# A graph kernel: keep flags and turned one-hot made by VectorE compares of spread destinations instead of by TensorE products

## What was changed

The keep flags are no longer prepared ahead and spread by TensorE. The destinations of two groups at a time are read from DRAM to 96 partitions (pass 1, with the one before) or 64 partitions (pass 2) by broadcast loads that ScalarE issues, and VectorE compares them: neighbour with neighbour for the keep flags, and with each partition's node number for the turned one-hot `stC`. TensorE's four keep products and four products that turned `S` go; `fill` issues two products of the identity with itself a group in pass 1 and three in pass 2, whose result nothing reads. ScalarE's copies of both results go, and ScalarE also issues the loads of edge attributes that SyncE issued before.

```diff
+        small = sb("small", [P, 2 * NG])
+        row_no = sb("row_no", [W, 1])
...
-        small = keep[:, :, :].rearrange("p g j -> p (g j)").bitcast(F32)
+        slots = small[0:W, 400:400 + NG]
+        near = flat[0:D, NG * J:NG * J + 2 * (2 * GE + 4)].rearrange("p (b c) -> p b c", b=2).bitcast(I32)
+        near2 = flat[0:W, 6592:6592 + 4 * GE].rearrange("p (b c) -> p b c", b=2).bitcast(I32)
...
+        def load_ends_pair(eng, i, r, before):
+
+            b, first = r // 2 % 2, (i * R + r) * GE
+            many = TAIL if isinstance(i, int) and i * R + r == FULL else 2 * GE
+            to = near if before else near2
+            eng.dma_start(to[:, b, 0:many + 1] if before else to[:, b, 0:many],
+                          dst[bass.ds(first - before, many + before)].rearrange("(a c) -> a c", a=1)
+                          .to_broadcast([D if before else W, many + before])).then_inc(s_row[b], 16)
+
+        def row_done(i, r, whole):
+
+            return landed(i, r, 16) + whole[r // 2 % 2]
+
+        ea_v = edge_attr[0:FULL * GE, :].rearrange("(g p j) c -> p g (j c)", p=P, j=J)
+
+        def load_pair(eng, i, r):
+            eng.dma_start(ea[:, r % R:r % R + 2, :, :].rearrange("p g j c -> p g (j c)"),
+                          ea_v[:, bass.ds(i * R + r, 2), :]).then_inc(s_ea[r % R // 2], 16)
...
+            sp.wait_ge(s_rel, 1)
+            sp.dma_start(near[:, 0, 0:1], dst[0:1].rearrange("(a c) -> a c", a=1).to_broadcast([D, 1])).then_inc(s_row[0], 16)
+            sp.dma_start(near[:, 0, 1:2 * GE + 1], dst[0:2 * GE].rearrange("(a c) -> a c", a=1).to_broadcast([D, 2 * GE])
+                         ).then_inc(s_row[0], 16)
+            load_ends_pair(sp, 0, 2, 1)
...
-            def body(i, steps):
-                for k in steps:
-                    if k % 2 == 0 and not (isinstance(i, int) and i * R + k < R):
-                        sp.wait_ge(s_T, freed(i, k + 1, R))
-                        load_pair(i, k)
...
+            def tile(n, which):
+                sp.wait_ge(s_number[which], n * 16 + (NUMBERED[which] + 16))
+                sp.sem_inc(s_tick, 1)
+                sp.wait_ge(s_spliced[which], n * BODY + SPLICED[which])
+                sp.sem_inc(s_tick, 1)
+                fetch_rows(sp, SP, side_row2, which, 0, P, kv_table, side2, s_fetched2)
 
             sp.wait_ge(s_kvtab, 16 * (NK + 1))
-            body(0, range(SPAN))
-            with sp.Fori(1, T0 // BODY) as n:
-                body(n * BODY, range(SPAN))
-            for i in range(T0 // BODY * BODY, FULL // R):
-                if i < BODIES * BODY:
-                    first = i % BODY * R
-                    body(i - i % BODY, range(first, first + R))
-                else:
-                    for r in (0, 2):
-                        sp.wait_ge(s_T, freed(i, r + 1, R))
-                        load_pair(i, r)
-                if i >= T0 + 5 and (i - T0) % 2 == 0:
-                    pair = (i - T0 - 6) // 2
-                    store_rows(pair * 8, pair * 8 + 8)
-
-
-            sp.wait_ge(s_T, freed(FULL // R, 1, R))
-            load_pair(FULL // R, 0)
-            e0, whole = FULL * GE, TAIL // J
-            sp.wait_ge(s_T, freed(FULL // R, 2, R))
-            sp.dma_start(ea[0:whole, 2, :, :].rearrange("p j c -> p (j c)"),
-                         edge_attr[e0:e0 + whole * J, :].rearrange("(p j) c -> p (j c)", j=J)).then_inc(s_single, 16)
-            sp.wait_ge(s_single, 32)
-            sp.dma_start(ea[whole:whole + 1, 2, 0:TAIL % J, :].rearrange("p j c -> p (j c)"),
-                         edge_attr[e0 + whole * J:E, :].rearrange("(a j) c -> a (j c)", a=1)).then_inc(s_ea[1], 16)
-
+            load_ends_pair(sp, 0, 0, 0)
+            load_ends_pair(sp, 0, 2, 0)
+            with sp.Fori(0, BODIES - 1) as n:
+                tile(n, 0)
+                fetch_number(sp, side_row2, 0, n * SPAN + (SPAN + SPAN // 2 - 1), s_number)
+                tile(n, 1)
+                fetch_number(sp, side_row2, 1, n * SPAN + (2 * SPAN - 1), s_number)
...
                     act.wait_ge(s_xe, ready(i, r))
-                    act.wait_ge(s_scan, freed(i, r, 2))
-                    act.copy(xeC[0:D, r % 2, :], bank[0][0:D, :])
-                    act.copy(keepC[:, r % 2, :], bank[1][0:D, :]).then_inc(s_xec, 1)
+                    act.wait_ge(s_hpT, freed(i, r, 2))
+                    act.copy(xeC[0:D, r % 2, :], bank[0][0:D, :]).then_inc(s_xec, 1)
+
+                def next_ends(r):
+                    g = i * R + r if isinstance(i, int) else R
+                    if r % 2 == 0 and 2 <= g <= FULL - 2:
+                        act.wait_ge(s_keep, ready(i, r - 1))
+                        load_ends_pair(act, i, r + 2, 1)
...
-                    act.wait_ge(s_T, ready(i, r))
-                    act.copy(stC[:, r % 2, :], bank[1][0:W, :]).then_inc(s_tc, 1)
+
+                def next_loads(r):
+                    g = i * R + r if isinstance(i, int) else R
+                    if r % 2 == 0 and 2 <= g <= FULL - 2:
+                        act.wait_ge(s_tc, ready(i, r - 1))
+                        load_ends_pair(act, i, r + 2, 0)
+                        act.wait_ge(s_Te, ready(i, r - 1))
+                        if g < FULL - 2:
+                            load_pair(act, i, r + 2)
...
-            step(dve.tensor_tensor(keep[:, :, :], tmpE[:, :, :], before, ALU.is_equal))
+            dve.wait_ge(s_iden, 7)
+            step(dve.tensor_scalar(slots, baseB[0:W, :], row_no[:, 0:1], 0.0, ALU.add, ALU.add))
...
+                def same_node(r):
+                    at = r % 2 * GE
+                    dve.wait_ge(s_row[r // 2 % 2], row_done(i, r, (16, 0)))
+                    dve.wait_ge(s_scan, freed(i, r, 2))
+                    pair = near[:, r // 2 % 2, :]
+                    dve.tensor_tensor(keepC[:, r % 2, :], pair[:, at + 1:at + 1 + GE], pair[:, at:at + GE],
+                                      ALU.is_equal).then_inc(s_keep, 1)
...
+                def turned_one_hot(r):
+                    at = r % 2 * GE
+                    dve.wait_ge(s_row[r // 2 % 2], row_done(i, r, (16 * TURNS + 16, 16 * TURNS)))
+                    dve.wait_ge(s_EQ, freed(i, r, 2))
+                    dve.tensor_scalar(stC[:, r % 2, :], near2[:, r // 2 % 2, at:at + GE],
+                                      slots[:, bass.ds(i * R + r, 1)], 1.0, ALU.is_equal, ALU.mult).then_inc(s_tc, 1)
...
                     if live(r):
+                        turned_one_hot(r)
                         queries(r)
...
+            def fill(times):
+
+                for _ in range(times):
+                    pe.matmul(bank[1][:, 0:P], ident[:, :], ident[:, :], start=True, stop=True)
...
-                        pe.matmul(bank[0][0:D, j:GE:J], xg[:, r % R, j, 0:D], ident[:, :], start=True, stop=True)
-                    for j in range(J):
-                        last = pe.matmul(bank[1][0:D, j:GE:J],
-                                         keep[:, bass.ds(i * R + r, 1), j].to_broadcast([P, D]), identb[:, :],
-                                         start=True, stop=True)
+                        last = pe.matmul(bank[0][0:D, j:GE:J], xg[:, r % R, j, 0:D], ident[:, :], start=True, stop=True)
                     last.then_inc(s_xe, 1)
+                    fill(2)
...
-                    pe.wait_ge(s_tc, freed(i, r, 1))
-                    pe.sem_inc(s_tick, 1)
-                    pe.wait_ge(s_S2, ready(i, r))
-                    pe.sem_inc(s_tick, 1)
-                    for j in range(J):
-                        last = pe.matmul(bank[1][0:W, j * P:(j + 1) * P], S[:, r % R, j, :], ident[:, :], start=True,
-                                         stop=True)
-                    last.then_inc(s_T, 1)
+                    fill(3)
...
-                        last = pe.matmul(bank[4 + b][:, j * D:(j + 1) * D], stC[:, b, j * P:(j + 1) * P],
+                        last = pe.matmul(bank[4 + b][:, j * D:(j + 1) * D], stC[:, b, j:GE:J],
```

More of the change, by code:

```diff
@@ L66 @@
 BODIES = TURNS // BODY
+LONG = (4, 10, 16, 22)
 NUMBERED = (BODIES * 16, BODIES * 16, (BODIES - 1) * 16)
@@ L96, in build @@
         rel = sb("rel", [P, NG, 2, J])
-        keep = sb("keep", [P, NG, J], BF16)
+        small = sb("small", [P, 2 * NG])
+        row_no = sb("row_no", [W, 1])
         base_i = sb("base_i", [1, NG], I32)
@@ L124, in build @@
         ident = sb("ident", [P, P])
-        identb = sb("identb", [P, P], BF16)
         first_row = sb("first_row", [P, P])
@@ L221, in build @@
         s_x1T, s_x1c, s_kv, s_kvD, s_kvA = sem("s_x1T"), sem("s_x1c"), sem("s_kv"), sem("s_kvD"), sem("s_kvA")
-        s_idx2, s_S2, s_T, s_tc, s_EQ = sem("s_idx2"), sem("s_S2"), sem("s_T"), sem("s_tc"), sem("s_EQ")
+        s_idx2, s_S2, s_tc, s_EQ = sem("s_idx2"), sem("s_S2"), sem("s_tc"), sem("s_EQ")
+        s_keep, s_row = sem("s_keep"), [sem("s_row0"), sem("s_row1")]
         s_p1, s_p2, s_p3, s_clip, s_exp = sem("s_p1"), sem("s_p2"), sem("s_p3"), sem("s_clip"), sem("s_exp")
@@ L231, in build @@
```

(78 more changed lines are left out.)

## The computation

```python
# layer 1, x1 = layernorm(x + layer1)
agg_sum = segment_sum(x[src], dst)
h_mean = agg_sum / maximum(deg, 1)[:, None]
out1 = batch_norm(x @ W_self1 + h_mean @ W_neigh1)
hp = relu(x @ W_pool + b_pool)
h_max = where(deg > 0, segment_max(hp[src], dst), 0)
out2 = batch_norm(x @ W_self2 + h_max @ W_neigh2)
layer1 = leaky_relu(out1 + out2)
# layer 2, out = layernorm(x1 + layer2)
E = edge_attr @ We + be
score = exp(clip(sum(K[src] * Q[dst] / sqrt(12) * E, head), -5, 5))
layer2 = segment_sum(V[src] * score, dst) / (segment_sum(score, dst) + 1e-6)
```

## Where the time went without the edit

| | |
|---|---|
| median of three runs | 4147.66 us (4146.75 to 4153.65) |
| profiled execution, its own time | 4143.35 us |
| its span | 4141.6 us |
| TensorE busy | 3824.6 us (92%) |
| GpSimd busy | 3019.7 us (73%) |
| VectorE busy | 2289.2 us (55%) |
| ScalarE busy | 1495.4 us (36%) |
| mean granted TensorE clock | 0.949 |

### Profiler output for the unedited kernel

How to read it: one execution, slowest core, us unless ns; L and a number is a source line. 1 busy time by engine, 2 the same in 40 slices (tenths; PEclk the granted TensorE clock), 3 DMA queues, 4 the chain that set the end, 5 groups by cost and what they waited for, 6 DMA issues and landing times.

```text
span 4141.6 us, 125732 instructions
## 1 busy us (share of the span) xinstructions
PE 3824.6 (92%) x30300; PEld 3326.7 (80%) x30300; DVE 2289.2 (55%) x5932; ACT 1495.4 (36%) x4259; POOL 3019.7 (73%) x3185
## 2 busy tenths in 40 slices
PE   7989998999899899899799999999999999999998
PEld 6777787787787787787688888888888888888887
DVE  6555555555455455555645555555555555555676
ACT  3333333333333333333433333333333333333344
POOL 7777777777777777777367777677777777777776
PEclk9999999999999999999799999999999999999999
DMA  3222222222222212221144444444444444444444
GB/s 95 42 42 43 43 43 42 43 43 42 43 42 43 43 42 42 43 42 41 52 113 118 122 118 115 113 115 119 119 120 118 115 115 119 118 115 117 119 131 110
DMA packets 227529, 337.67 MB, mean 82 GB/s; under 512 B 89357, under 2 KB 175672, under 8 KB 226824
## 3 DMA queue, kind: packets, MB, share of 16 engines
q0 software_dynamic: 126688, 233.82, 23.1%
q1 hardware_dynamic: 95736, 96.07, 7.8%
q10 hardware_dynamic: 4400, 0.55, 0.1%
HBM read 322.97 MB, written 7.22 MB: 80 GB/s over the span
## 4 chain that ended last, share of the span: by engine, by line
SPq 30%; PE 29%; issue 21%; POOL 12%; DMA 4%; DVE 2%; ACTq 1%; ACT 1%; DVEq 0%; POOLq 0%
SPq L296 19%; POOL kvg L567 11%; SPq L292 9%; PE bank L1358 6%; PE bank L1369 5%; PE bank L1401 4%; PE bank L1418 4%; PE bank L1360 3%; DMA kvg<-in_x_dram,idx 2%; PE bank L1410 2%; SPq L437 2%; PE bank L1519 1%; PE bank L1538 1%; PE bank L1555 1%; PE bank L1528 1%
## 5 line engine op out<-in xcount | busy, mean ns | idle before, releaser
L567 POOL DMA_INDIRECT kvg<-kv_table,idx x1588 | 1503.6, 947 | 549.3 <-issue 418.1
L567 POOL DMA_INDIRECT kvg<-in_x_dram,idx x1577 | 1493.9, 947 | 497.4 <-issue 458.0
L898 DVE TENSOR_TENSOR_SCAN scan<-keepC,scan,bank 96x512 f32<-96x512 bf16 x403 | 514.1, 1276 | 457.0 <-PE bank L1369 425.0
L1358 PE MATMUL bank<-ident,kvg 128*96 128x128 f32 x3224 | 455.3, 287 | 147.7 <-DMA kvg<-in_x_dram,idx 67.3
L1188 DVE COPY qwin<-bank 64x96 f32<-64x96 f32 x403 | 100.6, 250 | 805.8 <-PE bank L1555 678.9
L1418 PEld LDWEIGHTS bank<-S,scanE 128*96 128x96 f32 x3224 | 339.0, 168 | 249.7 <-issue 239.2
L1358 PEld LDWEIGHTS bank<-ident,kvg 128*96 128x96 f32 x3224 | 393.9, 174 | 174.1 <-DMA kvg<-in_x_dram,idx 86.5
L654 ACT COPY scanE<-bank 128x384 f32<-128x384 f32 x403 | 192.7, 478 | 855.1 <-PE bank L1410 687.2
L1519 PE MATMUL bank<-ident,S 128*64 128x128 f32 x3224 | 469.7, 292 | 13.7 <-DVE S L881 13.5
L1538 PE MATMUL bank<-qwin,scan 64*128 64x96 f32 x3224 | 464.7, 285 | 0.0
L1369 PE MATMUL bank<-eaC,w_pool 97*96 97x512 f32 x806 | 447.8, 638 | 0.0
(11 more groups left out here) (172 smaller groups left out, 5193.6 us busy)
## 6 DMA issues: line engine op xcount, KB each, us to landing
ea<-in_edge_attr_dram SPq DMA_DIRECT2D x201, 384.0 KB
msg<-in_x_dram SPq DMA_DIRECT2D x3072, 0.4 KB
scanE<-kv_table SPq DMA_DIRECT2D x3072, 0.8 KB
kvg<-kv_table,idx POOLq DMA_INDIRECT x1588
kvg<-in_x_dram,idx POOLq DMA_INDIRECT x1577
msg<-in_x_dram ACTq DMA_DIRECT2D x1408, 0.4 KB
kv_table<-stage SPq DMA_DIRECT2D x6, 672.0 KB, 3.8
xN<-in_x_dram SPq DMA_DIRECT2D x6, 336.0 KB, 3.2
```

The source lines that it names most:

```text
L567: pool.indirect_dma_start(out=to[:, q, j, :], out_offset=None, in_=table, in_offset=bass.IndirectOffsetOnAxis(ap=idx[:, q, j:j + 1], axis= ...
L898: dve.tensor_tensor_scan(out=scan[:, r % 2, :], data0=keepC[:, r % 2, :], data1=bank[2 + r % 2][0:D, :], initial=scan[:, (r + 1) % 2, GE - ...
L1358: pe.matmul(bank[0][0:D, j:GE:J], xg[:, r % R, j, 0:D], ident[:, :], start=True, stop=True)
```

## Timing with the edit

The kernel now needs 24.1% more time.

| | before | changed |
|---|---|---|
| median | 4147.97 us (4146.75 to 4153.65) | 5141.82 us (5132.69 to 5145.32) |
| ratio | | 1.2406 (95% interval 1.2388 to 1.2425) |
| span of the profiled execution | 4141.6 us | 5143.2 us |
| mean granted TensorE clock | 0.949 | 0.768 |

The kernel became slower by 24%. GpSimd's own timeline says in which pass. Two pairs of lines, before first: its first addition of the node stage, and its first gather of pass 2 (start us, us, engine, line, operation; in brackets the idle time before and its releaser).

A forecast was written before the change was run, and what follows sets the result against it. GpSimd's gathers were taken to bound both passes. From 4,141.6 us, 27 us won in pass 2 and 3 us in pass 1, less some 7 us of new waits, net 23 us: predicted 4,125 us, range 4,088 to 4,172 us.

The forecast's parts named there:

- GpSimd's gathers set the pace of both passes: Both passes: gather groups busy 2,997.5 us plus plain gaps of 876.1 us make 3,874 of the 4,141.6 us.
- The ceiling of 58 us: GpSimd's waits beyond plain gaps: 49 us for messages in pass 2, 9 us for sums in pass 1, the most winnable.
- TensorE's step in pass 2: Pass 2, TensorE's work on one group: predicted to shrink by 0.3 us.
- Fewer products in pass 2: Pass 2, TensorE: turning the one-hot, 1.17 us a group, gives way to three products, about 0.87 us.
- In pass 1 two unused products for the four keep products: Pass 1, TensorE: keep products of 0.64 us a group give way to two of 0.28 us, nearly nothing.
- the 3 us to be won there: Pass 1: quicker catch-up after TensorE's slow stretches was to return 3 us of GpSimd's waits.
- VectorE's compares were put off the path: One new compare per pass; in pass 2 VectorE idles 2.0 us a group before the query copy, which follows the compare.
- The case named as the strongest against the forecast: Pass 2: VectorE's compare or extra loads delay gathers 0.25 us a group, 100 us; about 4,225 us; slower by over 0.2%: 0.22.
- The new loads of destinations: Start of each pass: they share the DMA engines with the gathers and cost a few microseconds.

## Looking back

### Why the prediction was wrong

The prediction was 4,125 us, a little faster; the measured time is 5,142 us.

The main cause is a detail of the diff that the prediction passed over: the query products of pass 2 take every fourth column of the turned one-hot as their stationary operand, where they took 128 adjacent columns. With adjacent columns restored and all else as changed, the kernel took 4,287 us instead of 5,142 us; with the stepped operand alone put into the kernel before, it took 4,937 us instead of 4,143 us. The column step costs in two ways. The eight records of a group's query products take 2.18 us instead of 1.13 us, even at the full clock. And the clock falls: its mean in pass 2 was 0.95 before and 0.67 after. At the full clock TensorE's work on one group would take about 4.40 + 1.05 = 5.45 us (an estimate: 4.40 us is what it took at the full clock with adjacent columns restored, 1.05 us the products' growth), 403 x 5.45 = 2,196 us for the 403 groups of pass 2, 138 us over the 2,058 us before. Measured were 2,997 us, so by this estimate some 140 of the 940 us that pass 2 lost come with the longer loads themselves and some 800 us with the lower clock, at which the work on one group took up to 8.26 us.

The weight loads of these eight records take 1.94 us with the step against 0.96 us without it. The Trainium skill, "Advanced Engine Details and Errata", section "Memory Cachelines", says that SBUF has lines of 16 bytes, and that accesses which each go to another line are slower. A step of four float32 is 16 bytes, and the trace of these loads agrees.

Point by point:

- "GpSimd's gathers set the pace of both passes": right for the kernel before, and for pass 1 after. But TensorE was close behind in pass 2, with 4.61 us of work a group at the full clock against 2,058 / 403 = 5.1 us in which a group passed. After the change it took over there, at 1,000 busy us in 1,000, and GpSimd waited 1,086 us for messages where it had waited 90 us. The ceiling of 58 us, GpSimd's waits that the change could win back, bounded only the gain.
- TensorE's step in pass 2, its work on one group, was to shrink by 0.3 us (four products out, three in): this is where the prediction failed. At the full clock TensorE's work on a group grew from 4.61 us to about 5.45 us, over the 5.1 us in which a group passed, since the products that read the new operand were priced as unchanged. And the clock was held to be given, where its mean fell from 0.95 to 0.67.
- Fewer products in pass 2 counted as a gain. They are a loss: with adjacent columns, none, three and four unused products a group in pass 2 gave 4,908, 4,287 and 4,242 us, at a clock of 0.50, 0.85 and 0.94 there (the first of these runs left out the two of pass 1 too, which moved the end of pass 1 by no more than 5 us). Beside the stepped operand, six instead of three took the kernel from 5,142 us to 4,914 us. So three in place of the four products that turned the one-hot were too few to hold the clock: a second, smaller cause, 45 us by the step from three to four.
- In pass 1 two unused products for the four keep products were to be nearly nothing: right, 0.67 us a group for 0.64 us. But the 3 us to be won there did not come: GpSimd's waits for a group to be summed, which frees its buffer, rose from 30.5 to 63.5 us.
- VectorE's compares were put off the path, since VectorE stood idle 2 us a group: VectorE had the time, but the compare held up GpSimd. In pass 1 the mean gather went from 947 to 976 ns, 46 us in all, and pass 1 ended 57 us later. With adjacent columns restored, cutting the keep compare from 512 columns to 4 and keeping its loads brought the mean gather back to 949 ns, ended pass 1 40 us earlier and took the kernel from 4,287 to 4,242 us.
- The case named as the strongest against the forecast, VectorE's compare or the loads holding up gathers in pass 2 by 100 us, 4,225 us in all, names a mechanism that the runs show, at half that size, and in pass 1: in pass 2 of the changed kernel the mean gather went only from 947 to 952 ns. It is about a twentieth of the loss.
- The new loads of destinations were to cost a few microseconds at the start of each pass: right for VectorE, which waited for them once in each pass, 4.0 and 3.5 us. Whether they also delay gathered rows is open: with the keep compare cut and the loads kept, pass 1 still ended 16 us later than before, and no run shows why.

### What to carry to other kernels

When a diff moves data into another layout, price the instructions that read it, not only those that make it: here a column step of four doubled the time of the weight loads of products whose number and shape the diff left alone. Treat TensorE's clock as an outcome of the change: products that look like pure cost may hold it up, and a slow operand can bring it down for everything that follows. When GpSimd issues the gathers that set the pace, look where a new VectorE operation reads its inputs from, not only whether VectorE has time.

### What the runs showed of the hardware

- The clock fell while TensorE's records show no gap: 1,000 us busy in 1,000 at a mean of 0.67, and 999.92 at a steady 0.50. A busy TensorE in the profile's page is no sign that the clock will hold; more unused products raised it (0.67 to 0.87 with the stepped operand, 0.50 to 0.85 to 0.94 with adjacent columns), and slower weight loads for the same products lowered it (0.95 to 0.78 with the stepped operand alone put into the kernel before). Why slower loads lower the clock is open.
- The step does not cost every load the same. In pass 1 of the changed kernel, four transposes that load every fourth column took 0.57 us of weight loading, 0.14 us each, against 1.94 / 8 = 0.24 us for a record of the query products with the same step and 0.96 / 8 = 0.12 us with adjacent columns. Why is open.
- In pass 1 a gather was stretched only if VectorE's keep compare began up to about 0.4 us ahead of it or with it (1.08 to 1.30 us in the mean); one that began 0.2 us or more into the gather left it at 0.94 us. The Trainium skill, "SBUF — State Buffer", section "Who interferes with whom", says that VectorE and GpSimd share a pair of ports, and that a VectorE instruction with two inputs in SBUF contends with GpSimd's reads. The trace agrees: the compare with both inputs in SBUF stretches gathers, and the one-hot `S` with one input in PSUM, about as long an operation, leaves them at 0.94 to 0.95 us wherever it falls.
- Two tensors in SBUF are not needed for it. The one-hot compare of pass 2 reads one tensor and a column of node numbers from SBUF. Where it reads with a step (adjacent stationary columns, four unused products), gathers took 1.34 us in the mean when it began 0.2 us ahead of them, and 1.17 us also when it began 0.4 us into them; reading adjacent columns in the changed kernel, it stretched them to 1.09 us when it began 0.2 us ahead of them.
